# Distance product and spread-maxima product on all 128 rows of TensorE's array

## The edit

`left` and `right` get 128 rows instead of 15, and `mxd` gets 128 instead of 8. GpSimd fills the three with zeros once, at the start. ScalarE and VectorE write the same 15 and 8 rows as before, and the products read all 128 rows, with 128 rows of `ones` against `mxd`. The distance product's own line in the source is the same; its operands have grown.

```diff
--- before.py
+++ after.py
@@ -160,8 +160,8 @@
         sides = sb("sides", [P, T, 64], F32R)
         side_l = sides[:, :, 0:K_SIDE].rearrange("p t (g v) -> p t g v", v=V + 1)
         side_r = sides[:, :, 32:32 + K_SIDE].rearrange("p t (g v) -> p t g v", v=V + 1)
-        left = sb("left", [K_SIDE, N], F32R)
-        right = sb("right", [K_SIDE, N], F32R)
+        left = sb("left", [P, N], F32R)
+        right = sb("right", [P, N], F32R)
         msg_b = left_f[:, :].rearrange("p (t d) -> p t d", d=D)
         msg = msg_b
         ker_kadj = sb("ker_kadj", [P, T + 2, N])
@@ -189,7 +189,7 @@
         eh = sb("eh", [2 * HEADS, N])
         nei = sb("nei", [P, HEADS, N])
         mx = sb("mx", [2 * HEADS, 1])
-        mxd = sb("mxd", [2 * HEADS, HEADS])
+        mxd = sb("mxd", [P, HEADS])
         z = sb("z", [P, T, HEADS])
         ex = sb("ex", [P, T, HEADS])
         steps = sb("steps", [P, 2, T, HEADS])
@@ -486,6 +486,9 @@
             pool.memset(side_l[:, :, 0::2, V].bitcast(F32), 1.0)
             pool.memset(side_r[:, :, 0:2, 0].bitcast(F32), 1.0)
             pool.memset(ones[:, :], 1.0)
+            pool.memset(mxd[:, :], 0.0)
+            pool.memset(left[:, :].bitcast(F32), 0.0)
+            pool.memset(right[:, :].bitcast(F32), 0.0)
             for t in (c1[:, :, :], c1_hi[:, :, :].bitcast(F32), c1_lo[:, :, :].bitcast(F32)):
                 pool.memset(t[:, :, 0:HPAD], 0.0)
                 ins = pool.memset(t[:, :, HPAD + HN:HLEN], 0.0)
@@ -710,8 +713,8 @@
             def take_sides(q):
                 act.wait_ge(sides_turned, q + 1)
                 act.wait_ge(dist, 4 * q)
-                act.activation(left[:, :], bank(SIDE_BANK)[0:K_SIDE, :], ACT.Copy).then_inc(lr_ok, 1)
-                act.activation(right[:, :], bank(SIDE_BANK)[32:32 + K_SIDE, :], ACT.Copy).then_inc(lr_ok, 1)
+                act.activation(left[0:K_SIDE, :], bank(SIDE_BANK)[0:K_SIDE, :], ACT.Copy).then_inc(lr_ok, 1)
+                act.activation(right[0:K_SIDE, :], bank(SIDE_BANK)[32:32 + K_SIDE, :], ACT.Copy).then_inc(lr_ok, 1)
 
             def relu_msg(q):
                 act.wait_ge(msg_b_ok, q + 1)
@@ -1247,7 +1250,7 @@
                     pe.wait_ge(ker_ok, 4 * q + 5)
                 else:
                     pe.wait_ge(x3_ok, q + 1)
-                pe.matmul(bank(GUARD_BANK)[:, 0:HEADS], ones[0:2 * HEADS, :], mxd[:, :], start=True, stop=True,
+                pe.matmul(bank(GUARD_BANK)[:, 0:HEADS], ones[:, :], mxd[:, :], start=True, stop=True,
                           skip_group_check=True).then_inc(guarded, 1)
 
             def do_all(q, i):
@@ -1710,7 +1713,7 @@
 
                 dve.wait_ge(mx_ok, q + 1)
                 dve.wait_ge(guarded, q)
-                dve.tensor_scalar(mxd[:, :], ident[0:2 * HEADS, 0:HEADS], mx[:, 0:1], -1.0, ALU.mult, ALU.mult
+                dve.tensor_scalar(mxd[0:2 * HEADS, :], ident[0:2 * HEADS, 0:HEADS], mx[:, 0:1], -1.0, ALU.mult, ALU.mult
                                   ).then_inc(mxd_ok, 1)
 
             def exponents(q):
```

## What the kernel has to compute

```python
# third layer: the part with the distances (w_se has 3 rows)
s = x @ w_se.T + b_se
sq = jnp.sum(s * s, axis=-1)
dist = sq[:, :, None] + sq[:, None, :] - 2.0 * jnp.einsum('bnd,bmd->bnm', s, s)
A = jnp.exp(-dist) * mask
msg = jax.nn.relu(x @ w_msg.T + b_msg)
x_nmp = jnp.einsum('bnm,bmd->bnd', A, msg)
...   # two convolutions give x_conv; a GRU combines x_conv, x_nmp and x

# fourth layer: attention with 4 heads
e = e_i[:, :, :, None] + e_j[:, :, None, :]
e = jnp.where(e > 0, e, LRELU_SLOPE * e)
e = jnp.where(adj[:, None, :, :] > 0, e, NEG_INF)
attn = jax.nn.softmax(e, axis=-1)
out = jnp.einsum('bhnm,bhmd->bhnd', attn, h)
```

## The kernel as it stood

| what | value |
| --- | --- |
| time, median of 3 runs | 847.29 us (846.93 to 848.43) |
| time of the profiled execution | 848.29 us |
| its span in the trace | 846.5 us |
| TensorE products (PE), busy | 780.3 us, 92% |
| TensorE weight loads (PEld), busy | 686.7 us, 81% |
| VectorE (DVE), busy | 664.3 us, 78% |
| ScalarE (ACT), busy | 478.9 us, 57% |
| GpSimd (POOL), busy | 439.1 us, 52% |

### One profiled run, no edit

The page is one execution under the profiler, slowest core; times in us unless marked ns, Lnnn a source line. Parts: engine busy times, 40 slices in busy tenths (PEclk is TensorE's granted clock), DMA queues, the critical chain, the costliest instruction groups (busy, mean ns, idle before and its releaser), DMA issues. The chain is left out here.

```text
span 846.5 us, 22401 instructions
## 1 busy us (share of the span) xinstructions
PE 780.3 (92%) x8104; PEld 686.7 (81%) x8104; DVE 664.3 (78%) x1670; ACT 478.9 (57%) x1076; POOL 439.1 (52%) x500
## 2 busy tenths in 40 slices
PE   2689999999999999999999999999999999989724
PEld 1578789899898989899898989899898989777524
DVE  1464768887987879787988879787988979796956
ACT  3444666566656666566755666566755666544231
POOL 2324353755556483745556483755566474535243
PEclk9789999999999999999999999999999999999967
DMA  5110112104021212103021212103021210101010
GB/s 176 63 63 1 63 51 64 51 3 126 1 78 50 77 51 76 52 12 117 2 83 44 77 51 76 52 16 112 2 92 36 76 51 15 51 14 51 14 50 26
DMA packets 39426, 45.90 MB, mean 54 GB/s; under 512 B 4371, under 2 KB 22742, under 8 KB 39190
## 3 DMA queue, kind: packets, MB, share of 16 engines
q1 hardware_dynamic: 39318, 44.49, 16.3%
HBM read 40.15 MB, written 4.33 MB: 53 GB/s over the span
## 5 line engine op out<-in xcount | busy, mean ns | idle before, releaser
L1753 DVE SCALAR_TENSOR_TENSOR S<-nei,hx,adj_on 128x512 bf16<-128x512 f32 x256 | 177.4, 753 | 0.0
L1057 PEld LDWEIGHTS psum<-g,aT 128*128 128x128 f32 x1024 | 121.2, 195 | 11.6 <-issue 8.4
L1057 PE MATMUL psum<-g,aT 128*128 128x128 f32 x1024 | 121.7, 278 | 2.4 <-DVE g L1534 1.5
L1309 PEld LDWEIGHTS psum<-gp,S 128*128 128x128 bf16 x3072 | 101.1, 98 | 20.3 <-issue 19.8
L1309 PE MATMUL psum<-gp,S 128*128 128x66 bf16 x3072 | 105.8, 195 | 11.6 <-DVE S L1753 11.6
L503 POOL TENSOR_TENSOR ln_ve<-ln_mv,eps_col 128x4 f32<-128x4 f32 x64 | 32.2, 504 | 145.2 <-DVE ln_mv L1487 135.2
L963 PE MATMUL psum<-c_hi,w_hi 128*128 128x258 f32 (+2 forms) x320 | 101.7, 318 | 1.4 <-DVE c_lo L1561 0.9
L964 PE MATMUL psum<-c_lo,w_hi 128*128 128x258 f32 (+2 forms) x320 | 96.0, 300 | 0.0
L965 PE MATMUL psum<-c_hi,w_lo 128*128 128x258 f32 (+2 forms) x320 | 95.4, 298 | 0.0
L546 POOL TENSOR_TENSOR ker_kadj<-ker_kadj,aT 128x512 f32<-128x512 f32 x48 | 62.6, 1304 | 19.6 <-ACT ker_kadj L728 19.6
L508 POOL TENSOR_TENSOR ln_rs<-ln_ve,half_pow 128x4 f32<-128x4 f32 x64 | 70.9, 1107 | 0.0
(11 more groups left out here) (196 smaller groups left out, 2021.9 us busy)
## 6 DMA issues: line engine op xcount, KB each, us to landing
a_nat<-in_adj_dram SPq DMA_DIRECT2D x16, 1024.0 KB, 6.5
nei<-row_dram SPq DMA_DIRECT2D x64, 256.0 KB, 3.7
x_in<-in_x_dram SPq DMA_DIRECT2D x16, 256.0 KB, 3.3
out_dram<-fm SPq DMA_DIRECT2D x16, 256.0 KB, 2.5
ker_kadj<-in_L_gnn_conv_w_dram SPq DMA_DIRECT2D x1, 1088.0 KB
rz<-in_L_gnn_w_ih_dram SPq DMA_DIRECT2D x1, 384.0 KB
row_dram<-eh SPq DMA_DIRECT2D x16, 8.0 KB
gf<-in_L_gnn_w_hh_dram SPq DMA_DIRECT2D x1, 192.0 KB
```

The lines of the kernel that those rows point to most:

```text
L1057: ins = pe.matmul(bank(at)[:, t * P:(t + 1) * P], aT[b][:, j, t * P:(t + 1) * P], g[:, j, :], start=(j == 0), stop=(j == T - 1), skip_grou ...
L1309: ins = pe.matmul(dst, S[i % 2][:, j, tn * P:(tn + 1) * P], gp[p][:, j, i, :, :].rearrange("p s c -> p (s c)"), start=(j == 0 and p == 0), ...
L1753: ins = dve.scalar_tensor_tensor(out=S[i % 2][:, j, :], in0=nei[:, i, :], scalar=hx[:, j, D + i:D + i + 1], in1=adj_on[b][:, j, :], op0=AL ...
```

## Expected

It took TensorE to bound the middle of the span; 1.2 us plus 0.2 us made 1.4 us a graph, 22 us over 16 graphs, about 19 us arriving: 828 us, range 821 to 841.

## Timing with the edit

Change in run time: -3.1%.

| | before | after |
| --- | --- | --- |
| time, median | 847.17 us (846.93 to 848.43, 4 runs) | 821.23 us (820.49 to 822.16, 4 runs) |
| time of the profiled execution | 848.29 us | 821.64 us |
| its span | 846.5 us | 819.9 us |

The ratio is 0.9691, with a 95% interval of 0.9675 to 0.9708: 26 us less. The forecast of 828 us had the direction and the mechanism, but it counted 19 us; the measured runs straddle the lower end of its range of 821 to 841.

What follows compares the result with a forecast made beforehand.

Steps and rivals of the forecast that it cites:

- the mechanism: On TensorE, weight loads no longer hide under the running product when occupied rows change between 128 and 15, about 0.38 us.
- TensorE bounds the middle of the run: Between 300 and 350 us TensorE always has work in flight, so its stream's loss or gain there sets the end.
- The broken pace: Around a distance product on TensorE, starts take 0.86 us where the steady pace would need 0.48 us.
- The way to a slower end: Waits ahead of these products break the pace, nothing is gained, memsets delay the start: 848.5 us; chance of slower 0.04.
- 0.3 us as the mean of the four distance products of a graph: Estimated saving per distance product on TensorE, allowing for neighbours of another type; 1.2 us for a graph's four.
- 0.2 us for the product with the spread maxima: Estimated saving on TensorE for each graph's small product, taken as half of 0.38 us.
- 3 of 22 us do not arrive: Of 22 us over 16 graphs about 19 us arrive: first and last graphs not TensorE-bound, VectorE at 83% causes waits.
- The first and the last graphs give nothing: The first graph and the last ones are not bound by TensorE, so not all of the 22 us arrives.
- The memsets cost about a microsecond of GpSimd at the start: The added zero fills take about a microsecond of GpSimd at the start of the kernel.

## Review

### Why the forecast had the direction and the mechanism right, and the size too small

The change made the kernel faster, from 847.2 to 821.2 us (ratio 0.9691, interval 0.9675 to 0.9708). The main cause: TensorE sets the pace for most of the run, and each time it went from a product on 128 rows to one on 15 or 8 rows and back, the weight loads did not run ahead of the products. A distance product among convolution products cost 0.39 us more than its columns take. Filled up with zero rows to 128, it costs what any product of 512 columns costs, 0.23 us to its successor instead of 0.43, and its two neighbours lose nothing. Summed over the run, the stretches around the 64 distance products shortened by 23.4 us and those around the 16 products with the spread maxima by 3.9 us.

Point by point:

- *TensorE bounds the middle of the run, so what its stream saves reaches the end.* Right. The turn of the pipeline can be read from the four transposes ahead of each graph's distances (one line's instructions: duration in ns, minimum, median and maximum, then first and last start in us), before and after:

```profile
L1097 PE MATMUL psum<-ident,sides x64: 272/273/291, 62.4 to 760.7; 128*48 128x128 f32 x64
```

```profile
L1100 PE MATMUL psum<-ident,sides x64: 272/273/291, 60.9 to 733.2; 128*48 128x128 f32 x64
```

  The 15 turns between the first and the last of them took 760.7 - 62.4 = 698.3 us before and 733.2 - 60.9 = 672.3 us after: 26.0 us, 1.73 us a turn, which is what the five products of a graph saved in the middle of the run.
- *The broken pace comes from the change of rows and not from the waits ahead of these products.* Right. The kernel after has the same waits and an unbroken pace. With `left` and `right` on 96 rows in place of 128 the kernel took 820.9 us, with 64 rows, where waits and zero fills are the same too, 845.7 us (one run each). With 15 rows and each distance product issued twice in a row it took 862.1 us: the second copy added only 0.23 us, so a product on few rows is not slow in itself; the two borders cost. The way to a slower end that the forecast named, 848.5 us, did not come.
- *0.3 us as the mean of the four distance products of a graph, 0.2 us for the product with the spread maxima, 1.4 us a graph.* Too small; this is the term of the sum that was mis-sized, 22 us over 16 graphs. The forecast had read 0.38 us at one of the four and took a fifth off for neighbours of another type. Over all graphs the four saved 0.29, 0.39, 0.39 and 0.39 us, a mean of 0.37; only the one between transposes in float32 and products in bf16 has less to give back. The small product saved 0.28 us in 15 of the graphs; in the last, at a granted clock of 0.50 (1.2 GHz) after the change and 1.00 before it, its stretch took 0.28 us longer, so the mean is 0.24 us. That makes 1.71 us a graph and 27.3 us for 16.
- *3 of 22 us do not arrive, as VectorE will make TensorE wait now and then.* Wrong in the cause: between 100 and 700 us the traces show no wait of TensorE for anything, before or after. Its longest waits for VectorE in the whole run (us in total, times, longest) were, before and after:

```profile
PE psum L1309 <- DVE S L1753: 11.6, 4, 10.6
```

```profile
PE psum L1312 <- DVE S L1756: 11.2, 3, 10.4
```

  One wait of over 10 us near the end makes up nearly all of it, and it was there before. No new wait appeared, although VectorE's busy share over those 15 turns rose from 83% to 85%. About 2 us did fail to arrive, but in the last graph and mostly through the clock (next point); that the term came near in size is luck. VectorE itself waited less: its idle time until the spread maxima fell from the first of these lines (before) to the second (after). With the distance products alone on 128 rows it was 26.9 us.

```profile
  DVE z L1724: 38.9, 15
```

```profile
  DVE z L1727: 24.4, 15
```

- *The first and the last graphs give nothing.* Half right. The first graphs gave as much as the others. The last did not: from its transposes to the end of the span it took 846.5 - 760.7 = 85.8 us before and 819.9 - 733.2 = 86.7 us after, so the 1.4 us that its four distance products saved and 0.9 us more were lost there. Most of that is the granted clock's doing. Busy us (x instructions) of PE, PEld, DVE, ACT and POOL, then clock, DMA share and GB/s, in a stretch shortly after the transposes, before and then after:

```profile
762.50:766.50 4.00, 4.00 (x68) 3.60 (x68) 4.00 (x8) 2.85 (x7) 0.00 (x0) 1.00 0.00 0
```

```profile
735.06:738.48 3.42, 3.42 (x19) 3.42 (x18) 3.42 (x7) 1.64 (x4) 0.00 (x0) 0.50 0.00 0
```

  At 0.50 (1.2 GHz) TensorE's convolution products started 0.21 us apart instead of 0.12, and 16 products took 3.38 us that had taken 1.89 us before: 1.5 us. TensorE had been idle for 2.1 of the 7.1 us ahead of this stretch, and before the change for 2.1 of 7.5 us at the same place, where the clock stayed at 1.00; why it fell in one and not in the other is open. The 1.5 us by which the kernel after was ahead at its first transposes lie before any product of the change. They are not the change's: the kernel on 15 rows with each distance product doubled was further ahead there, at 59.5 us.
- *The memsets cost about a microsecond of GpSimd at the start.* Right: 0.10, 0.53 and 0.53 us. They are off the path, as the kernel after reached its first transposes no later.

The distance product alone on 128 rows, with the other left on 8, gave 825.7 us. The second part of the change is worth the remaining 4 us, which is its own 3.9 us on TensorE.

The Trainium skill, *TensorEngine Tiling (Array Packing)*, lists under "Available Configurations" arrangements of the array of 128, 64 and 32 rows, and under "Key Properties" it says: "Changing tiling mode (not just tile) drains the TensorE". The runs fit this, though they do not show how the array is set: 96 rows among products of 128 cost nothing (0.23 us to the successor), 64 and 15 rows cost the same (0.43 us), and a second product of 15 rows right behind the first adds only 0.23 us. The Trainium skill's *TensorE: Matmul & The Clock Gate*, under "Why this matters for your kernels", says that a single product with 32 rows takes the time of one with 128. That holds for the columns here, 0.23 us on 15 rows (a second product behind the first) and on 128; it does not hold for what a lone product of few rows costs among products of 128 rows, where the two borders add 0.39 us.

One thing stays open: whether the time at a border is the array running empty, or a weight load that can't start until it has. The trace shows both together (the load starts with its product, and the next product comes late), and no run took them apart.

### What to carry to other kernels

A product with a short contraction that stands alone among products on 128 rows pays at both borders; in this kernel 0.39 us each time, more than its own 0.23 us. Zero rows remove that at no cost in the stream, since here 512 columns took 0.23 us of it on 15 rows as on 128, and one fill at the start is enough where later writes touch only the real rows. To find such products, look in the timeline of TensorE for a product whose successor starts later than its columns explain and whose weight load starts together with it; and when TensorE is never idle in that stretch, count the saving whole.

### What the runs showed of the hardware beyond the forecast

- The price belongs to the borders more than to the product: about 0.39 us around 512 columns among products of the same type, and still 0.28 us around 4 columns on 8 rows. It is the same for 15 as for 64 rows (0.43 us to the successor in both).
- 96 rows are as good as 128 (820.9 us against 821.2): the border lies above 64 rows (845.7 us) and not above 96.
- Few columns in the weights do no such harm. The transposes with 128 rows and 8 columns of weights start on time, 0.11 us after the convolution before them, in the timeline after:

```profile
332.37 0.28 PE L967 MATMUL psum<-c_lo,w_hi 128*128 128x258 f32 x1
332.49 0.28 PE L968 MATMUL psum<-c_hi,w_lo 128*128 128x258 f32 x1
332.60 0.60 PE L1244 MATMUL psum<-ident,hx 128*8 128x128 f32 x4
```
- The turns of the variants, from the same transposes as above, each over 15 turns: the distance product alone on 128 rows, the distance products twice on 15 rows, and the changed kernel with 64 rows.

```profile
L1099 PE MATMUL psum<-ident,sides x64: 272/273/292, 61.3 to 737.5; 128*48 128x128 f32 x64
```

```profile
L1097 PE MATMUL psum<-ident,sides x64: 272/273/292, 59.5 to 771.5; 128*48 128x128 f32 x64
```

```profile
L1100 PE MATMUL psum<-ident,sides x64: 272/273/293, 62.3 to 756.8; 128*48 128x128 f32 x64
```

  They took 676.2, 712.0 and 694.5 us, against 698.3 us before. Per turn that is 1.47 us less (four distance products), 0.91 us more (four more products at 0.23 us) and 0.25 us less (the small product alone): each change of the stream arrived whole, or within 0.03 us of it.
